# Four gathered tiles in every third step and one message sum a step in the last message layer of a graph network

### Which function is being tuned?

```python
def _L3_gnn_ref(h, efeat, src, dst, W1, b1, W2, b2, bias, gamma, beta):
    w = jax.nn.relu(efeat @ W1 + b1) @ W2 + b2
    w = w.reshape(E, IN_DIM, OUT_DIM)
    msg = jnp.einsum('ei,eio->eo', h[src], w)
    agg = jax.ops.segment_sum(msg, dst, num_segments=N)
    deg = jax.ops.segment_sum(jnp.ones((E,), h.dtype), dst, num_segments=N)
    out = agg / jnp.maximum(deg, 1.0)[:, None] + bias
    r = jax.nn.relu(out)
    mean = jnp.mean(r, axis=0)
    var = jnp.mean((r - mean) ** 2, axis=0)
    return (r - mean) * jax.lax.rsqrt(var + BN_EPS) * gamma + beta
```

### What was edited?

In the last layer only, `tiles_by_pe` is 4 instead of 3 in every third step (`b == 2`), and GpSimd fetches 4 tiles there instead of 5. The fourth tile's picks go to PSUM bank 5; the transposed running sums that lay there move to bank 7, beside the transposed messages, with a wait of the one for the copy of the other, and ScalarE's copy and store stand one half step earlier. The two product buffers become one tile, and the sum over the inputs is taken once a step, after the second half's product, over both halves (128x2048 elements) instead of once for each half.

```diff
@@ tiles_by_pe
+    if p == L3 and b == 2:
+        return 4
     return 2 if p == 1 else 3
@@ buffers
-        prod = [take(2 * CH) for _ in range(2)]
+        prod = take(4 * CH)
...
-        apart = take(NG * 3 * P // 2).bitcast(bf16)
+        apart = take(NG * 4 * P // 2).bitcast(bf16)
...
-            return bank(7, CH)[:, 2 * RW:3 * RW] if p == 1 else bank(5, RW)
+            return bank(7, CH)[:, 2 * RW:3 * RW] if p in (1, L3) else bank(5, RW)
...
-            first = (((0, 1), (2, 3), (4, 6))[b] if plain(p) else (6,))[k // 3]
+            first = (((0, 1), (2, 3), (4, 6))[b] if plain(p) else (6, 5))[k // 3]
@@ ScalarE, last layer
-            half_steps(act, [(relu3, 2, None), (hots_apart(L3), 0, 0), (copy_y(L3), 12, 0), (hots(L3), 1, 0), (store_y(L3), 13, 0)])
+            half_steps(act, [(relu3, 2, None), (hots_apart(L3), 0, 0), (copy_y(L3), 11, 0), (hots(L3), 1, 0), (store_y(L3), 12, 0)])
@@ TensorE, turn_in
-                        pe.wait_ge(msg_ready, s_ * 2 + halves_before(p) + 2)
+                        pe.wait_ge(msg_ready, s_ + (halves_before(L3) + 1) if p == L3 else s_ * 2 + halves_before(p) + 2)
...
-                        if p == 1:
+                        if p in (1, L3):
                             pe.wait_ge(y_copied, n)
@@ VectorE, scale
-                        dve.wait_ge(msg_ready, q - 1)
+                        dve.wait_ge(msg_ready, s_ + halves_before(L3) if p == L3 else q - 1)
...
-                    v.tensor_tensor(prod[h].rearrange("p (k o i) -> p k o i", i=F, o=F),
+                    v.tensor_tensor(prod[:, h * 2 * CH:(h + 1) * 2 * CH].rearrange("p (k o i) -> p k o i", i=F, o=F),
@@ VectorE, message
-                    v.tensor_reduce(msg[b][:, h * TPC * F:(h + 1) * TPC * F].rearrange("p (k o) -> p k o", o=F),
-                                    prod[h].rearrange("p (k o i) -> p k o i", i=F, o=F), X, ALU.add).then_inc(msg_ready, 1)
+                    first, halves = (0, 2) if p == L3 else (h, 1)
+                    v.tensor_reduce(msg[b][:, first * TPC * F:(first + halves) * TPC * F].rearrange("p (k o) -> p k o", o=F),
+                                    prod[:, first * 2 * CH:(first + halves) * 2 * CH].rearrange("p (k o i) -> p k o i", i=F, o=F),
+                                    X, ALU.add).then_inc(msg_ready, 1)
@@ VectorE, order of the last layer
-                    half_steps(dve, [(scale, 4, None), (pick, 2, None), (message, 4, None), (scan, 8, 1)])
+                    half_steps(dve, [(scale, 4, None), (pick, 2, None), (message, 4, 1), (scan, 8, 1)])
```

More of the change, by code:

```diff
@@ L729, in hots_apart @@
             def hots_apart(p):
-                m = tiles_by_pe(p)
                 def stage(s_, h, b, r):
+                    m = tiles_by_pe(p, b)
                     act.wait_ge(key_loaded[b], (turns(p, r, b) + 1) * 16)
```

### What does the profiler show before the change?

One profiled execution on the slowest core, in us unless ns is written; L12 is line 12 of the kernel. 1 busy time (PEld: TensorE's weight loads), 2 busy tenths in 40 slices (PEclk: granted clock), 3 DMA queues, 4 the chain that ended last, 5 costly groups with the idle time before them and its releaser, 6 DMA issues. The chain is left out here.

```text
span 6669.6 us, 149783 instructions
## 1 busy us (share of the span) xinstructions
PE 5497.2 (82%) x42095; PEld 4016.5 (60%) x42095; DVE 5941.2 (89%) x6933; ACT 3096.4 (46%) x5301; POOL 4881.3 (73%) x4609
## 2 busy tenths in 40 slices
PE   6676767677765799996999799979996987968885
PEld 3343433343433577775888588858885987945553
DVE  8999999999999777776999699969997987959996
ACT  5666666666665433333444344434442000025553
POOL 7888777777776677776777677767776776757775
PEclk8989898988897899998999899989998998979998
DMA  5444444444444333333444344434443332322221
GB/s 168 162 161 160 159 158 162 158 162 158 158 158 146 102 105 105 104 105 78 118 116 117 82 117 117 118 82 117 117 118 72 79 71 61 78 39 54 53 53 34
DMA packets 821080, 747.22 MB, mean 112 GB/s; under 512 B 307526, under 2 KB 568513, under 8 KB 820732
## 3 DMA queue, kind: packets, MB, share of 16 engines
q1 hardware_dynamic: 447868, 346.14, 19.6%
q10 hardware_dynamic: 237552, 311.17, 13.2%
q0 software_dynamic: 135568, 88.78, 8.4%
HBM read 427.70 MB, written 317.85 MB: 112 GB/s over the span
## 5 line engine op out<-in xcount | busy, mean ns | idle before, releaser
L617 POOL DMA_INDIRECT xg<-node_table,idx x3166 | 2994.8, 946 | 1154.3 <-issue 881.9
L955 PE MATMUL psum<-kw_sb,arena 128*128 128x256 f32 x6464 | 1734.5, 381 | 0.3 <-DVE arena L1310 0.3
L890 PE MATMUL psum<-arena 128*128 128x144 bf16 x22410 | 1529.3, 227 | 191.4 <-ACT arena L748 124.9
L890 PEld LDWEIGHTS psum<-arena 128*128 128x128 bf16 x22410 | 1447.0, 98 | 299.8 <-issue 242.4
L1319 DVE TENSOR_REDUCE arena<-arena 128x64 f32<-128x1024 f32 x1010 | 1221.6, 1210 | 167.0 <-PE psum L911 166.7
L552 POOL DMA_INDIRECT xg<-in_x_rep,idx x808 | 1142.7, 1414 | 249.9 <-issue 223.1
L1310 DVE TENSOR_TENSOR arena<-psum,xg 128x1024 f32<-128x1024 f32 x1010 | 1222.0, 1210 | 96.3 <-PE psum L957 77.7
L955 PEld LDWEIGHTS psum<-kw_sb,arena 128*128 128x128 f32 x6464 | 1041.8, 191 | 344.2 <-issue 97.8
L826 PE MATMUL psum<-arena,wa_sb 128*128 128x512 f32 x808 | 572.1, 847 | 490.4 <-DVE arena L1097 485.4
L757 ACT COPY arena<-psum 128x128 f32<-128x128 f32 x707 | 185.9, 263 | 1597.1 <-PE psum L932 1577.5
L1121 DVE TENSOR_TENSOR_SCAN arena<-arena 128x1026 f32<-128x1026 f32 x404 | 905.5, 2283 | 0.3 <-issue 0.3
(11 more groups left out here) (216 smaller groups left out, 6105.9 us busy)
## 6 DMA issues: line engine op xcount, KB each, us to landing
softmax_sums<-arena ACTq DMA_DIRECT2D x202, 1024.0 KB, 5.9
arena<-edge_hidden SPq DMA_DIRECT2D x606, 256.0 KB
arena<-start_mask SPq DMA_DIRECT2D x202, 256.0 KB, 3.7
edge_hidden<-arena ACTq DMA_DIRECT2D x202, 256.0 KB
xg<-node_table,idx POOLq DMA_INDIRECT x3166
running_sums<-arena ACTq DMA_DIRECT2D x707, 64.0 KB
arena<-src_key SPq DMA_DIRECT2D x404, 96.0 KB
arena<-ef_parts SPq DMA_DIRECT2D x1212, 21.0 KB
```

What stands on the lines that cost most here:

```text
L617: pool.indirect_dma_start(xg3[:, b, k * F:(k + 1) * F], None, tables[p], bass.IndirectOffsetOnAxis(ap=idx3[:, b, k:k + 1], axis=0)).then_i ...
L890: last = te.matmul(ps_g(p, b, k), hot[b][:, (j * m + k) * P:(j * m + k + 1) * P], xs[part][:, j * GF:(j + 1) * GF], start=(j == 0 and part ...
L955: last = te.matmul(o, hb[q][:, k * P:(k + 1) * P], kw3_sb[:, :], start=True, stop=p == 1)
```

### What were the times without the change?

| | |
|---|---|
| median of 3 runs | 6675.14 us |
| the profiled execution's own time | 6671.39 us |
| its span | 6669.6 us |
| mean granted TensorE clock | 0.923 |
| busy: VectorE | 5941.2 us (89%) |
| busy: TensorE matmul | 5497.2 us (82%) |
| busy: GpSimd | 4881.3 us (73%) |
| busy: ScalarE | 3096.4 us (46%) |
| last layer, first to last L801 | 5955.8 to 6599.7 us |

### What was expected?

It took a VectorE-TensorE loop to set the last layer's step, VectorE's own work afterwards: 6.34 - 0.34 - 0.06 + 0.12 = 6.06 us, 0.28 less, over 101 steps 28 us: 6647 us, range 6634 to 6666.

### Faster or slower?

New time over old: 0.9946, so faster.

| | before | after |
|---|---|---|
| median | 6675.66 us (4 runs) | 6637.0 us (4 runs, 6635.08 to 6639.64) |
| ratio | | 0.9946, 95% interval 0.9934 to 0.9958 |
| span of the profiled execution | 6669.6 us | 6637.8 us |
| last layer, first to last L801 | 643.9 us | 607.9 us (5958.4 to 6566.3) |
| steady step there | 6.34 us | 6.02 us, the mean of three (18.07 / 3) |

The kernel became 38.7 us faster; by the interval, between 28 and 44 us. The last layer alone shortened by 36.0 us in the trace. The spans of the two profiled executions differ by less, 31.8 us: in the one after, the layer began 2.6 us later, behind seven layers that the change leaves alone, and from the last L801 to the end it took 71.5 us for 69.9.

What follows compares the result with a forecast made beforehand.

Steps and rivals of the forecast that it cites:

- VectorE and TensorE held each other, and not GpSimd: Last layer's steady step: a loop of 6.33 us, a whole step; VectorE works about 6.00 of it and waits 0.34.
- GpSimd fits only just, and with fourteen gathers doesn't stop a shorter step: Last layer: five gathers take GpSimd 6.3 us a step; fourteen in three steps need 5.9 a step.
- the sum makes the fourth tile affordable: Second product to mask: one reduction leaves the loop, so VectorE's 4.3 us covers TensorE's 3.5, or 4.1 with the tile.
- The slower way that it named: TensorE still ends the wait; 33 four-tile steps each pay 0.62 + 0.36 us in the loop: 6701 us; slower 0.07.
- The price of the wait: VectorE's idle time before masking the gather matmuls, 0.34 us a step, should go.
- One sum fewer saves 0.06 us: VectorE, each step: 0.14 us fixed for an instruction, some 0.08 of it overlapped, so one reduction fewer saves 0.06.
- The fourth tile at 0.12 us a step: VectorE, every third step: 0.21 us more masking and 0.15 more summing, 0.12 a step.
- VectorE would end last in such a step: Four-tile step, second product to mask: VectorE's own work about 4.3 us against TensorE's 4.1.
- Loading and draining the pipeline should stay: Loading and draining of the pipeline: no change expected.

### Why was the prediction right, and where its terms were off?

The kernel fell from 6675.66 to 6637.0 us; forecast were 6647, within 6634 to 6666. **The main cause is that taking both halves' products in one sum, behind the second product, broke a loop between VectorE and TensorE that had set the steady steps of the last layer, while the fourth tile kept GpSimd from setting it instead.** VectorE's idle time in that layer went from 32 to 2 us in 560, and the step from 6.34 to 6.02 us.

- *That VectorE and TensorE held each other, and not GpSimd: right.* Five gathers a step made GpSimd look equally tight. With one of its fifteen gathers in three steps simply left out of the kernel before, the time stayed (ratio 1.0003, 0.9994 to 1.0013), and GpSimd only waited longer for VectorE.
- *That GpSimd fits only just, and with fourteen gathers doesn't stop a shorter step: right.* The one sum without the fourth tile gave only 15.6 us, with VectorE waiting for gathered rows 33 times in 570 us. With the one sum, no fourth tile and that gather left out, so that no engine did the tile's work, the kernel took 6620.02 us: every step after the loading ran at 5.85 us, and VectorE's masks had no idle time before them.
- *That the sum makes the fourth tile affordable: right.* The tile without the one sum made the kernel 42.5 us slower, since its matmuls and its mask lengthened the loop: VectorE's wait for the gather matmuls went from 0.34 to 0.90 us in every third step. About 21 us of this came from 13 steps in which TensorE ran slower, which the prediction didn't have. The slower way that it named, 6701 us if the loop stayed, is much like this kernel at 6714 us. So the parts don't add: beside the same 19 runs of the kernel before, minus 15.6 and plus 42.5 us alone, minus 34.8 together.
- *The price of the wait was the step that missed.* It was put at the 0.34 us of idle time shown. From the start of the first product to the start of the mask the distance fell from 1.54 to 1.11 us, 0.43: an instruction that doesn't wait starts some 0.09 us before the end of its neighbour, and one that waits loses that too.
- *One sum fewer saves 0.06 us: right.* Two sums took 1.13 and 1.12 us from start to start, the one 2.19. The Trainium skill (Vector Engine (DVE) Microarchitecture Reference, section 5.2, "Rate slope and fixed cost") gives about 75 ns for an instruction after overlap; the 0.06 us measured here is somewhat less.
- *The fourth tile at 0.12 us a step was too low: 0.17.* Mask and sum cost 0.38 us in every third step, as forecast (0.36), but TensorE's 36 matmuls also end too late for the mask by 0.14 us. That VectorE would end last in such a step, with 4.3 us of work behind the second product against TensorE's 4.1, missed. VectorE's own work took 4.13 us in the step before (6291.41 to 6295.54); the four-tile mask came 4.26 us behind the product (6297.27 to 6301.53). TensorE, busy without a pause since the first product, began the weights that hang on the second one 0.28 us after its end; in the kernel before, where it waited for it, 0.05 us after.
- *"Loading and draining the pipeline should stay" missed by 2.5 us.* From the first mask of the layer to the fourth it took 23.17 us before and 20.69 after. At the other end, from the last L801 (ScalarE's relu ahead of the edge matrices) to the end of the kernel, it took 1.6 us more.

The sum as the traces have it: 6.34 - 0.43 - 0.06 + 0.17 = 6.02 us a step, 31 us in the 97 steps after the fourth mask. Loading adds 2.5, and a single step of 7.96 us in the kernel before, with TensorE slowed, has no like after: 1.6. These make 35 of the last layer's 36.0 us in the trace, against 28 forecast. Over 101 steps the wait was worth 9 us more than forecast and the fourth tile cost 5 us more; that these two partly cancel was luck. The rest up to the 38.7 us of the medians is of the size of their scatter: runs of the kernel before lay between 6664.97 and 6677.52 us, and against the median of the 19 that ran beside the experiments, 6671.76, the gain is 34.8 us.

### What carries over to other kernels?

Where two engines each seem to fill a step, look for the delay between a wait's end and the start behind it: GpSimd's first gather of a step started as far behind VectorE's product (0.74 us) as where it plainly waited for it (0.75), so it was led; leaving a little of its work out settles it in one run. Between two engines that hand a buffer to and fro, move work that neither hand-over needs out of the loop before giving it more, and have the next engine in line relieved at the same time: here the one sum alone gave less than half (15.6 of 34.8 us), and the fourth tile alone lost 42.5. Price a wait by start-to-start distances and not by the idle time of the row, as overlap with the neighbour comes back with it.

### What did the runs show of the hardware?

TensorE's clock fell for a few us at a time in kernels where some of its waits for VectorE's product last about 1 us. With the fourth tile and two sums a step it had been granted 1.00 and been busy 6.02 of 8.00 us from 6295 to 6303 us; it then waited 1.11 us for VectorE's product, and the eight weight matmuls behind took 2.08 us instead of 1.13, at a granted clock of 0.67 from 6303.5 to 6308 us, that is partly at the lower level of 1.2 GHz and partly back at 2.4. Another wait of 1.10 us in the same kernel, at 6324.41 us, had no such effect (1.14 us), so the length of that one wait doesn't decide it. The kernel before, which waits 0.89 us for the second product in a steady step (at 6302.53 us), had one fall after the loading, after a wait of 0.90 us, in its timeline:
```profile
6353.30 0.39 PE L975 MATMUL psum<-bias_rows,ones_rows 32*128 32x512 bf16 x2 [0.90 <-DVE arena L1310]
6353.61 1.93 PE L979 MATMUL psum<-l3w_sb,arena 64*128 64x256 f32 x8
```
The granted clock was 0.64 from 6353.3 to 6358 us, and the mask behind came 1.95 us late. With the fourth tile and two sums there were 13 such steps. The Trainium skill (TensorE: Matmul & The Clock Gate, Part 1) says that the gate knows just the two levels and that activity releases the lower one; 2.08 against 1.13 us fits two levels a factor of two apart. The changed kernel, in which TensorE is busy 530 of 560 us, was granted 1.00 over that stretch, its matmuls wait 0.7 us at most for the product, and after the loading none of its groups of eight weight matmuls took as long as 1.6 us.
